# Fillers at the start of a graph kernel read a tile zeroed by VectorE, nine of them instead of five

## The chip, the cores and the metric

The kernel runs on the 8 cores of one Trainium2 chip, each with its own share of the batch and no talk between them. A core has five engines with a queue of instructions each: TensorE (PE, its weight loads PEld), VectorE (DVE), ScalarE (ACT), GpSimd (POOL) and SyncE (SP, which issues the DMAs here). The metric is the device time in microseconds of the slowest of the eight cores.

## The reference, cut to what matters

Four graph layers run on `x` (128 graphs, 128 nodes, 256 features) with an adjacency matrix per graph; each is followed by a residual sum and a layer norm. The first is a gated graph network of three steps, the other three are attention over the neighbours.

```python
A = (adj != 0).astype(x.dtype)
for i in range(3):                                   # layer 0, gated
    m = jnp.einsum('bnd,de->bne', h, weight[i])
    aggr = jnp.einsum('bst,bsd->btd', A, m)
    h = _gru_cell(aggr, h, w_ih, w_hh, b_ih, b_hh)
x = _layernorm(x + h)
...
h = (x @ proj_kernel + proj_bias)                    # layer 1, 8 heads; 2 and 3 have one
logit = jax.nn.leaky_relu(lf + ls, negative_slope=0.2)
attn = jax.nn.softmax(jnp.where(G == 1, logit, NEG_INF), axis=2)
x = _layernorm(x + jnp.einsum('bijh,bjhc->bihc', attn, h))
```

## The kernel before

Each core takes 16 graphs, in eight pairs. The gated layer is done pair by pair and step by step: `agg` (features summed over the neighbours), `gates_h` and `gates_u` (the gates' products with the old state and with the sum, each product in three passes of split weights `whh_hi`, `whh_lo`, `wc_hi`, `wc_lo`), and `turn` (back to nodes). The three attention layers run in five streams between these.

A planner writes one list of steps for each engine, and the engines work through their lists in that order, held by semaphores alone. Ahead of the first gates the weights are prepared. A "fold" (`panel`, L807) multiplies a step's weight `wT` with one gate's `w_ih`: four products of 128x256 in f32, which the profile counts as eight passes. Three folds (one for each gate: `below<-in_wih` is the first gate's weight, the two `xn<-in_wih` the second and third) stand on PE before the first gates. ACT and DVE split each fold's result (`wc_hi`, `wc_lo`), and split `w_hh` as it lands (`whh_hi` L1038 on ACT, `whh_lo` L1189 on DVE, from the loads `y<-in_whh`, `below<-in_whh`). The first gates (L789 to L791) wait for `whh_split` and for the split of the first pair's features. SP issues the loads in the order of `LOADS`: `wT_0`, three `wih`, `xT_0`, `vectors`, three `whh`, and then the rest.

Where the plan leaves PE idle, `keep_warm` puts in fillers: products of a 128x128 tile with itself, into `node_bank`, which nobody reads (L847). Ahead of the first `agg` they multiply the f32 identity `ident`, which POOL makes (a memset, then a select) and announces by `ident_ready`; later ones take a bf16 copy. One f32 filler is two passes. How many go before the first fold is worked out from the planned start of that fold and `IDENT_READY`: five here. DVE's first step, `consts`, waits for `ident_ready` too and makes small selection tiles (L1158 to L1166).

Of the kernel before, what the change touches and what calls it, by code (L numbers as in the profile page):

```python
# [23 lines left out]
P = 128  # L24
# [84 lines left out]
CONSTS = 4300  # L109
SMALL_PRODUCT = 56  # L110
IDLE_PRODUCT = 213
IDENT_READY = 1600

LEAN = [[1513265, 4656678, 173881], [16253, -13034, 2244641], [-1367378, 2152529, 2588646], [-1797917, 882177, 36488], [607023, -1428411, -2147343], [629068, -2124745, 1911906], [3590359, 1646090, -778489], [-673060, 2050164, 367366], [-669447, 1013920, 369190]]
PAIR_LEAN = [1245610, -3436, 1408674, -2018956, -2771778, 1233468, 1088886, -1244905]
# [15 lines left out]
def node_taken(k):  # L131

    kind, g = NODE[k - 1]
    return [(("act" if kind == "turn" and SLOTS[g][1] < LAYERS - 1 else "dve", (kind, g)), LAT), (("pe", (kind, g)), 0)]
# [229 lines left out]
def keep_warm(orders, done, T):  # L364

    out, end, k = [], 0, 0
    for part in orders["pe"]:  # L370
        start = done["pe", part] - T["pe", part][0]
        n = int(FILL * (start - end) / (SMALL_PRODUCT if k else IDLE_PRODUCT))
        if not end:

            n = int((start - IDENT_READY) / (2 * IDLE_PRODUCT))
        if n and (not k or max(done[t] for t, _ in node_taken(k)) + LAT <= end):
            out.append(("fill", k, n))
        out.append(part)
        end, k = done["pe", part], k + (part[0] in ("agg", "turn"))
    orders["pe"] = out  # L380
# [15 lines left out]
def make_schedule():  # L396
# [23 lines left out]
    for _ in range(len(T)):  # L420
# [5 lines left out]
        for u, _ in followers[t]:  # L426
            missing[u] -= 1
            if not missing[u]:
                ready[u[0]][u] = max(done[b] + lag for b, lag in T[u][1])
    keep_warm(orders, done, T)  # L430
    return orders, max(done.values())


def graph_layers(nc, t, out):
# [8 lines left out]
    with ExitStack() as ctx:  # L443
        def sb(name, shape, dt=F32):
            return ctx.enter_context(nc.sbuf_tensor(name, shape, dt))
# [4 lines left out]
        def sem(name):  # L450
            return ctx.enter_context(nc.semaphore(name))
# [31 lines left out]
        bi, bh, b_col, *a_sides = (vectors[:, lo:hi] for lo, hi in zip(ends[:-1].tolist(), ends[1:].tolist()))  # L483
        a_cols = {m + 1: a.rearrange("p (c w) -> p c w", c=KC) for m, a in enumerate(a_sides)}
        ident = sb("ident", [P, P])
        ident_b = sb("ident_b", [P, P], BF16)
        pick16 = sb("pick16", [6 * H, 2 * H])
        pick2 = sb("pick2", [6, 2])
# [73 lines left out]
        raw_pT = {1: as_weights(prob[1][1]), 2: as_weights(result[0]), 3: as_weights(result[1])}  # L562


        ident_ready = sem("ident_ready")

        dve_wrote, pool_wrote = sem("dve_wrote"), sem("pool_wrote")
        weight_in = {m: sem(f"weight_in_{m}") for m in LOADS if "x" not in m and "adj" not in m}
# [217 lines left out]
        def _(pe):  # L786
# [49 lines left out]
            def fill(k, n):  # L836

                if k:
                    kind, last = NODE[k - 1]

                    pe.wait_ge(u_ready if kind == "agg" else turn_drained, last + 1)
                    pe.wait_ge(consts_done, 1)
                else:
                    pe.wait_ge(ident_ready, 1)
                eye = ident_b if k else ident
                for _ in range(n):
                    pe.matmul(node_bank[:, 0:P], eye[:], eye[:], start=True, stop=True)  # L847

# [297 lines left out]
        def _(dve):  # L1146
            wrote = [0]

            def settle(instruction):

                wrote[0] += 1
                instruction.then_inc(dve_wrote, 1)
                dve.wait_ge(dve_wrote, wrote[0])

            def consts():

                dve.wait_ge(ident_ready, 1)
                dve.memset(sel16[:], 0.0)  # L1158
                dve.memset(sel2[:], 0.0)
                dve.tensor_copy(ident_b[:], ident[:])  # L1160
                dve.tensor_tensor(pick16[:], ident[0:6 * H, 0:2 * H], ident[0:6 * H, 2 * H:4 * H], ALU.add)
                settle(dve.tensor_tensor(pick2[:], ident[0:6, 0:2], ident[0:6, 2:4], ALU.add))
                dve.tensor_tensor(pick16[:], pick16[:], ident[0:6 * H, 4 * H:6 * H], ALU.add)
                settle(dve.tensor_tensor(pick2[:], pick2[:], ident[0:6, 4:6], ALU.add))
                dve.tensor_copy(sel16[0:6 * H], pick16[:].unsqueeze(2).to_broadcast([6 * H, 2 * H, P]))
                dve.tensor_copy(sel2[0:6], pick2[:].unsqueeze(2).to_broadcast([6, 2, P])).then_inc(consts_done, 1)  # L1166
# [130 lines left out]
            def attend(q, j, phase):  # L1297
# [56 lines left out]
                if kind == "A" and layer == 3:  # L1354
# [6 lines left out]
                    for k in range(n):  # L1361
                        norm_part(q, 3, k, y[s])
                    norm_stats(q, 3)

            stages = {"consts": consts, "biases": biases, "heads": heads, "whh": split_whh, "centre": centre, "panel": panel, "xsplit": split_x,
                      "edges": find_edges, "negs": masks, "agg": aggregate, "gates_u": before_n, "gru": new_state, "turn": turn,
                      "norm0": first_norm, "att": attend}
# [53 lines left out]
```

## Time and profile before

| what | value |
|---|---|
| time before, median of 3 | 416.77 us |
| time of the profiled execution | 416.77 us |
| its span (slowest core, core 7) | 415.0 us |
| spans of the eight cores | 412.4 to 415.0 us |
| PE busy | 404.0 us (97%) |
| PE's share of the chain that ended last | 94% |

The span goes from the first to the last instruction of a core; the execution's time is 1.77 us longer. One of the three runs took 457.43 us; the other two lie at 416.64 and 416.77 us. Busy time of PE counts a pass whose end is modelled, so a full row doesn't say at which pace PE works: the distance from one pass to the next does.

### The profile page before, as it was taken

The page shows a single profiled execution, that of the slowest core. Times are in us where ns is not written, and L with a number is a line of the kernel's source. Part 1 is how long each engine was busy: PE and PEld are TensorE (multiplying, and loading weights), DVE is VectorE, ACT ScalarE, POOL GpSimd, SP SyncE. Part 2 cuts the span into 40 slices and gives each one's busy share as a digit, 9 for nine tenths or more (in the row PEclk, how much of TensorE's full clock was granted, in tenths as well). Part 3 has the DMA queues.
Part 4 walks back from the last instruction along what each step waited for, and adds up shares of the span by engine and source line. Part 5 has one row for each costly group of instructions (what it writes and reads, how often), then busy time and mean ns, then how long its engine had stood idle before and what let it go on. Part 6 is the DMA issues. An engine that isn't in the chain of part 4 may idle for free.

```text
span 415.0 us, 10091 instructions; the slowest of 8 cores (412.4 to 415.0 us)
## 1 busy us (share of the span) xinstructions
PE 404.0 (97%) x3708; PEld 381.9 (92%) x3708; DVE 264.8 (64%) x676; ACT 274.8 (66%) x792; POOL 178.3 (43%) x425
## 2 busy tenths in 40 slices
PE   7999999999999999999999999999999999999993
PEld 6999999999999999999999999999999998889992
DVE  3776434765665667686646766774576567758873
ACT  2354424346788856757768866458775969999783
POOL 1052315233428244835524444651554413616665
PEclk9999999999999999999999999999999999999997
DMA  6830000110100000220000000000000000000002
GB/s 182 261 130 2 2 0 2 39 27 12 55 2 1 2 2 21 62 67 9 2 25 2 2 2 0 27 2 2 2 0 28 2 0 2 3 2 2 3 2 101
DMA packets 6815, 11.26 MB, mean 27 GB/s; under 512 B 880, under 2 KB 2288, under 8 KB 6768
## 3 DMA queue, kind: packets, MB, share of 16 engines
q1 hardware_dynamic: 6768, 10.63, 8.3%
q8 instruction: 30, 0.49, 0.5%
q14 instruction: 17, 0.14, 0.1%
HBM read 8.53 MB, written 2.10 MB: 26 GB/s over the span
## 4 chain that ended last, share of the span: by engine, by line
PE 94%; DVE 2%; DMA 2%; issue 1%; SPq 0%; POOL 0%; POOLq 0%; ACT 0%; DVEq 0%
PE gates_rz L789 11%; PE gates_rz L791 11%; PE gates_rz L790 11%; PE gates_ih L789 6%; PE gates_ih L790 5%; PE gates_ih L791 5%; PE node_bank L865 5%; PE node_bank L847 5%; PE att_bank L807 5%; PE att_bank L1002 3%; PE att_bank L1027 3%; PE att_bank L789 3%; PE att_bank L791 2%; PE att_bank L790 2%; PE node_bank L917 2%; PE att_bank L949 2%
## 5 line engine op out<-in xcount | busy, mean ns | idle before, releaser
L709 POOL TENSOR_TENSOR hn<-h_feat,tr 128x256 f32<-128x256 f32 x48 | 36.1, 752 | 70.9 <-ACT tr L1078 70.5
L789 PE MATMUL gates_rz<-h_hi,whh_hi 128*128 128x256 f32 x192 | 57.6, 300 | 0.5 <-issue 0.5
L789 PE MATMUL gates_rz<-u_hi,wc_hi 128*128 128x256 f32 x192 | 56.6, 295 | 0.0
L791 PE MATMUL gates_rz<-u_hi,wc_lo 128*128 128x256 f32 x192 | 53.7, 279 | 0.0
L791 PE MATMUL gates_rz<-h_hi,whh_lo 128*128 128x256 f32 x192 | 53.6, 279 | 0.0
L790 PE MATMUL gates_rz<-u_lo,wc_hi 128*128 128x256 f32 x192 | 53.6, 279 | 0.0
L790 PE MATMUL gates_rz<-h_lo,whh_hi 128*128 128x256 f32 x192 | 53.6, 279 | 0.0
L1107 ACT ACTIVATE prob<-prob,mtop 128x128 f32<-128x128 f32 x128 | 49.6, 392 | 2.8 <-DVE mtop L1317 2.7
L1251 DVE SCALAR_TENSOR_TENSOR hn<-tr,hn 128x256 f32<-128x256 f32 x48 | 22.8, 476 | 40.3 <-ACT hn L1073 40.2
L1067 ACT ACTIVATE tr<-gates_rz,half_b 128x256 f32<-128x256 f32 x48 | 22.7, 473 | 36.2 <-PE gates_rz L791 35.0
L789 PEld LDWEIGHTS gates_rz<-h_hi,whh_hi 128*128 128x128 f32 x192 | 36.2, 188 | 1.6 <-issue 1.6
L1317 DVE TENSOR_REDUCE mtop<-prob 128x4 f32<-128x512 f32 (+2 forms) x50 | 28.3, 573 | 13.5 <-ACT prob L1102 13.2
L789 PEld LDWEIGHTS gates_rz<-u_hi,wc_hi 128*128 128x128 f32 x192 | 36.1, 188 | 0.5 <-issue 0.4
L790 PEld LDWEIGHTS gates_rz<-u_lo,wc_hi 128*128 128x128 f32 x192 | 36.4, 189 | 0.1
L790 PEld LDWEIGHTS gates_rz<-h_lo,whh_hi 128*128 128x128 f32 x192 | 36.4, 189 | 0.0
L791 PEld LDWEIGHTS gates_rz<-h_hi,whh_lo 128*128 128x128 f32 x192 | 36.3, 189 | 0.0
L791 PEld LDWEIGHTS gates_rz<-u_hi,wc_lo 128*128 128x128 f32 x192 | 36.2, 189 | 0.0
L1259 DVE SCALAR_TENSOR_TENSOR hn<-tz,hn 128x256 f32<-128x256 f32 x48 | 21.9, 455 | 21.4 <-POOL hn L709 21.4
L1078 ACT ACTIVATE tr<-hn,vectors 128x256 f32<-128x256 f32 x48 | 24.5, 510 | 13.1 <-DVE hn L1252 13.0
L727 POOL TENSOR_SCALAR veps<-mv 128x2 f32<-128x2 f32 (+1 forms) x36 | 7.3, 204 | 56.2 <-DVE mv L1286 55.0
L1073 ACT ACTIVATE hn<-gates_ih,half_bh 128x256 f32<-128x256 f32 x48 | 22.8, 474 | 8.8 <-PE gates_ih L791 8.1
L789 PE MATMUL gates_ih<-h_hi,whh_hi 128*128 128x256 f32 x96 | 28.4, 296 | 0.0
(243 smaller groups left out, 1329.9 us busy)
## 6 DMA issues: line engine op xcount, KB each, us to landing
h_feat<-in_xT SPq DMA_DIRECT2D x8, 256.0 KB, 4.5
x_in<-in_x SPq DMA_DIRECT2D x8, 256.0 KB, 5.6
out<-result SPq DMA_DIRECT2D x7, 256.0 KB, 2.0
adj_in<-in_adj SPq DMA_DIRECT2D x8, 128.0 KB, 5.8
y<-in_wT SPq DMA_DIRECT2D x2, 256.0 KB, 5.6
xn<-in_wih SPq DMA_DIRECT2D x2, 256.0 KB, 5.0
y<-in_whh SPq DMA_DIRECT2D x2, 256.0 KB, 7.0
below<-in_wih SPq DMA_DIRECT2D x1, 256.0 KB, 3.9
```

Source lines behind the costliest of these rows:

```text
L709: pool.tensor_tensor(dd[c][:], h_feat[r][:, c, :], nn[c][:], ALU.subtract).then_inc(d_ready[c], 1)
L789: pe.matmul(o, w_hi, x_hi, start=start, stop=False, skip_group_check=True)
L790: pe.matmul(o, w_hi, x_lo, start=False, stop=False, skip_group_check=True)
L791: return pe.matmul(o, w_lo, x_hi, start=False, stop=stop, skip_group_check=True)
L807: last = pe.matmul(bank[:, dc * D:(dc + 1) * D], w_step[:, kc, dc * P:(dc + 1) * P], w_gate[:, kc, :], start=(kc == 0), stop=(kc == KC - 1))
L1067: act.activation(tr[c][:], bank3(gates_rz[c], 2)[:, 0, :], ACT.Tanh, bias=half_b[:, c:c + 1], scale=0.5)
L1073: act.activation(hn[c][:], bank3(gates_ih[c], 2)[:, 1, :], ACT.Identity, bias=half_bh[:, 2 * KC + c:2 * KC + c + 1], scale=0.5).then_inc(r ...
L1078: act.activation(nn[c][:], pre[c][:], ACT.Tanh, bias=bi[:, 2 * KC + c:2 * KC + c + 1]).then_inc(n_ready[c], 1)
L1107: last = act.activation(e, e, ACT.Exp, bias=mtop[s][u % 2][:, h:h + 1], accum_out=zsum1[s][:, u // 2, HU * (u % 2) + h:HU * (u % 2) + h + 1])
L1251: settle(dve.scalar_tensor_tensor(pre[c][:], tr[c][:], 1.0, hn[c][:], ALU.add, ALU.mult))
L1259: dve.scalar_tensor_tensor(dd[c][:], tz[c][:], 1.0, dd[c][:], ALU.add, ALU.mult).then_inc(e_ready[c], 1)
L1317: dve.tensor_reduce(mtop[s][u % 2][:, 0:w], prob[s][u % 2][:, 0:w, :], AX.X, ALU.max, negate=True).then_inc(mtop_ready[s], 1)
```

## The change

A tile `blank` is zeroed by DVE as the first thing in `consts`, ahead of the wait for `ident_ready`, and announced by a semaphore of its own. The f32 fillers (all that stand ahead of the first `agg`, ten products before and fourteen now) wait for that and read `blank`. Those ahead of the first fold are nine, given by a constant.

```diff
-IDENT_READY = 1600
+FIRST_FILLERS = 9
...
         if not end:
 
-            n = int((start - IDENT_READY) / (2 * IDLE_PRODUCT))
+            n = FIRST_FILLERS
...
+        blank = sb("blank", [P, P])
...
-        ident_ready = sem("ident_ready")
+        ident_ready, blank_ready = sem("ident_ready"), sem("blank_ready")
...
                 else:
-                    pe.wait_ge(ident_ready, 1)
-                eye = ident_b if k else ident
+                    pe.wait_ge(blank_ready, 1)
+                eye = ident_b if k else blank
...
             def consts():
 
+                dve.memset(blank[:], 0.0).then_inc(blank_ready, 1)
                 dve.wait_ge(ident_ready, 1)
```

PE from its first instruction to the first gates, before; a row is an instruction with its count, `below` and `xn` hold the raw gate weights and `y_0` is the step's weight:

```order
L847 MATMUL node_bank<-ident 128x128 x5
L807 MATMUL att_bank<-below,y_0 128x256 x4
L807 MATMUL att_bank<-xn,y_0 128x256 x4
L847 MATMUL node_bank<-ident 128x128
L807 MATMUL att_bank<-xn,y_0 128x256 x4
L847 MATMUL node_bank<-ident 128x128 x2
L789 MATMUL gates_rz<-h_hi,whh_hi 128x256
```

The same stretch of PE now:

```order
L848 MATMUL node_bank<-blank 128x128 x9
L808 MATMUL att_bank<-below,y_0 128x256 x4
L808 MATMUL att_bank<-xn,y_0 128x256 x4
L848 MATMUL node_bank<-blank 128x128
L808 MATMUL att_bank<-xn,y_0 128x256 x4
L848 MATMUL node_bank<-blank 128x128 x2
L790 MATMUL gates_rz<-h_hi,whh_hi 128x256
```

Four more fillers stand ahead of the first fold, the fillers read another tile, and the rest stands as it stood. DVE's first instructions, before:

```order
L1158 MEMSET sel 128x1024 [waits ident_ready]
L1159 MEMSET sel 128x128
L1160 CAST ident_b<-ident 128x128
L1161 TENSOR_TENSOR pick<-ident 48x16
L1162 TENSOR_TENSOR pick<-ident 6x2
```

And now:

```order
L1158 MEMSET blank 128x128
L1160 MEMSET sel 128x1024 [waits ident_ready]
L1161 MEMSET sel 128x128
L1162 CAST ident_b<-ident 128x128
L1163 TENSOR_TENSOR pick<-ident 48x16
```

One memset stands ahead of the wait that was DVE's first.

## Rows read from the trace of the kernel before

**Rows 1.** The page: granted clock in 40 slices; chain that ended last, by engine.

```profile
PEclk9999999999999999999999999999999999999997
...
PE 94%; DVE 2%; DMA 2%; issue 1%; SPq 0%; POOL 0%; POOLq 0%; ACT 0%; DVEq 0%
```

**Rows 2.** Spans and mean granted clock of four of the cores.

```profile
core 1: 412.7 us, clock 0.997
...
core 5: 412.4 us, clock 0.995
core 6: 413.6 us, clock 0.995
core 7: 415.0 us, clock 0.995
```

**Rows 3.** PE's waits, whole span, core 7: total us, times, longest.

```profile
PE node_bank L847 <- POOL ident L689: 1.5, 1, 1.5
PE att_bank L807 <- DMA below<-in_wih: 1.2, 1, 1.2
PE att_bank L1016 <- DVE below L1328: 0.6, 1, 0.6
```

**Rows 4.** Timeline of PE, core 7: start us, us, operation [idle before it, and releaser].

```profile
1.51 2.50 PE L847 MATMUL node_bank<-ident 128*128 128x128 f32 x10 [1.51 <-POOL ident L689]
5.19 3.75 PE L807 MATMUL att_bank<-below,y 128*128 128x256 f32 x8 [1.18 <-DMA below<-in_wih]
8.73 3.15 PE L807 MATMUL att_bank<-xn,y 128*128 128x256 f32 x8
...
11.94 1.89 PE L807 MATMUL att_bank<-xn,y 128*128 128x256 f32 x8
13.67 0.61 PE L847 MATMUL node_bank<-ident 128*128 128x128 f32 x4
14.03 0.37 PE L789 MATMUL gates_rz<-h_hi,whh_hi 128*128 128x256 f32 x1
```

**Rows 5.** Two stretches, core 7: length, PE busy (count), granted clock, DMA share, GB/s.

```profile
5.50:8.50 3.00, 3.00 (x8) 1.00 0.74 235
12.00:13.50 1.50, 1.50 (x9) 1.00 1.02 365
```

**Rows 6.** Timeline of PE, core 5.

```profile
4.51 2.58 PE L807 MATMUL att_bank<-below,y 128*128 128x256 f32 x8 [0.49 <-DMA below<-in_wih]
6.93 1.89 PE L807 MATMUL att_bank<-xn,y 128*128 128x256 f32 x8
...
12.09 0.36 PE L789 MATMUL gates_rz<-h_hi,whh_hi 128*128 128x256 f32 x1 [0.88 <-DVE whh_lo L1189]
```

**Rows 7.** Timeline of PE, core 1.

```profile
8.21 1.89 PE L807 MATMUL att_bank<-xn,y 128*128 128x256 f32 x8
...
12.25 0.36 PE L789 MATMUL gates_rz<-h_hi,whh_hi 128*128 128x256 f32 x1
```

**Rows 8.** Timeline of PE, core 6: the last pass of the fillers, and the first gate.

```profile
3.59 0.42 PE L847 MATMUL node_bank<-ident 128*128 128x128 f32 x1
...
13.12 0.36 PE L789 MATMUL gates_rz<-h_hi,whh_hi 128*128 128x256 f32 x1
```

**Rows 9.** Timeline of POOL, core 7: its memset of the identity's tile.

```profile
0.72 0.20 POOL L688 MEMSET ident<- 128x128 f32 x1 [0.29 <-POOLq L1414]
```

**Rows 10.** Timeline of DVE, core 7.

```profile
1.74 0.91 DVE L1158 MEMSET sel<- 128x1024 uint32 x1 [1.74 <-POOL ident L689]
2.62 0.17 DVE L1159 MEMSET sel<- 128x128 uint32 x1
...
9.61 0.69 DVE L1212 TENSOR_TENSOR wc_lo<-att_bank,wc_hi 128x512 fp32r<-128x512 f32 x1 [4.88 <-ACT wc_hi L1048]
```

**Rows 11.** Chain that ended last, core 5, 3 to 13 us: start us, us, what.

```profile
3.51 7.06 DMA y<-in_whh
```

**Rows 12.** The three loads of `whh`, core 6.

```profile
DMA to landing us min/median/max: 7.7/7.9/8.1
```

**Rows 13.** The same, core 7.

```profile
DMA to landing us min/median/max: 6.7/7.3/8.2
```

## The prediction

> **What bounds the kernel now.** I read the page first. PE holds 94% of the chain that ended last [rows 1], and the list of what PE waited for shows only a handful of entries: the three longest are 1.5, 1.2 and 0.6 us [rows 3]. So after the start PE runs through its list nearly without a gap, and a microsecond saved before the first gates is a microsecond of the span, unless a later wait takes it back. The first two of those waits are in the stretch that the change touches: PE idle until 1.51 us for the identity, and again from 4.01 (1.51 + 2.50) to 5.19 us for the first gate weight [rows 4].
>
> Next I read PE's timeline of that stretch for its pace. In the third fold, eight passes go from 11.94 to 13.67 us: 1.73 / 8 = 0.216 us a pass. In the first, eight go from 5.19 to 8.73: 3.54 / 8 = 0.443 us a pass [rows 4]. The same instruction is twice as slow early on. The granted clock doesn't say so: it reads 1.00 for 5.5 to 8.5 us as for 12.0 to 13.5, with 8 passes in 3.0 us there and 9 in 1.5 us here [rows 5], and the slices of the page show nothing at the left end either [rows 1]. [...] The second fold of core 7 and the filler behind it tell when. Its 3.15 us end at 11.88, where the next fold's 11.94 follows a filler that takes 0.22; so its passes are spread over about 2.99 us. With x slow passes, 0.443 x + 0.216 (8 - x) = 2.99, x = 5.55, and the rise is at 8.73 + 5.55 × 0.443 = 11.19 us, 6.00 us after the folds began.
>
> The other cores show the same with another moment. Core 5 has its folds at 4.51 and 6.93 [rows 6]: 2.42 us for eight passes, so 3.04 slow ones, and the rise at 5.86, 1.35 us after its folds began. These two are the extremes of the eight. The spans follow: the first gate starts at 14.03 on core 7, 13.12 on core 6, 12.25 on core 1, 12.09 on core 5 [rows 4, 6 to 8], and span less first gate is 400.97, 400.48, 400.45 and 400.31 [rows 2]. So cores differ by when their first gate starts, apart from 0.5 us more that core 7 loses later.
>
> **The change part by part.** *Earlier fillers.* POOL's memset starts at 0.72 us [rows 9], and I take that for DVE's too, whose list opens with the new memset. DVE's memset of 128x128 took 0.17 us and that of 128x1024 took 0.91 us, both on words of the same size [rows 10]; the first is the same shape, so I take 0.17 and keep 0.91 as the far end. From POOL's identity to PE's first filler there is about 0.05 us; fillers then start at 0.72 + 0.17 + 0.05 = 0.94 us instead of 1.51 (1.68 at the far end). On DVE the memset is hidden: its next instruction waits until 1.74 us anyway [rows 10]. Were that cover gone, `consts` would end 0.17 us later, and DVE idles 4.88 us behind it.
>
> *Four more fillers.* Ten passes begin at 1.51 and the tenth at 3.59 [rows 4, 8]: 2.08 / 9 = 0.231 us a pass at the lower clock. Eighteen passes from 0.94 let the first fold begin at 0.94 + 18 × 0.231 = 5.10 us. On core 7 the weights are there at about the same time (its fold began at 5.19), so nothing is lost; on core 5 (4.51) the fold begins 0.6 us later if the clock is still low. With the far end of the memset the fold begins at 5.84. On the other side, if the clock rises during the fillers they end earlier, and PE waits for the weights as now: no loss.
>
> *The rise.* Now PE works without a gap from 0.94 us to the folds. Over the eight cores the rise came 1.35 to 6.00 us after the start of the work that ran on unbroken; I take the same from 0.94 us, so 2.3 to 6.9 us. That is the assumption of the sum, and it is bounded below by no move at all (a rival).
>
> *What it is worth.* At the higher clock throughout, a fold takes 8 × 0.216 = 1.73 us; from the second fold of core 1, all at the higher clock, to its first gate it is 12.25 - 8.21 = 4.04 us [rows 7]. So the first gate would come 5.77 us after the start of the folds, and each slow pass adds 0.443 - 0.216 = 0.227 us. For core 7: folds from 5.19, slow until 6.94 at the latest, (6.94 - 5.19) / 0.443 = 3.95 slow passes, 0.90 us: first gate at 5.19 + 5.77 + 0.90 = 11.86 instead of 14.03.
>
> *What is late next.* The split of `whh`. On core 5 PE already waits 0.88 us for it: the first `whh` load is issued at 3.51, takes 7.06 us, and the gate starts at 12.09, which is 1.52 us after that landing at 10.57 [rows 6, 11]. So a first gate can't be earlier than landing + 1.52. The shortest of the three `whh` loads, which I take for the first issued, needs 6.7 us on core 7 and 7.7 on core 6 [rows 12, 13]: floors of 3.51 + 6.7 + 1.52 = 11.73 and 3.51 + 7.7 + 1.52 = 12.73.
>
> *The sum.* Core 7: 11.86 + 400.97 = 412.8. Core 6: 12.73 + 400.48 = 413.2. Core 1: about 11.8 + 400.45 = 412.3. Core 5: 412.4 as before. The slowest is 413.2, bound by a load, so of the 2.2 us that core 7 gains the execution keeps 415.0 - 413.2 = 1.8. The profiled execution took 416.77 us with a span of 415.0, 1.77 around it, and it equals the median of the runs. So 413.2 + 1.77 = 415.0 us, 0.4% less.
>
> [...]
>
> **The rivals.** *A. The rise moves, as above:* 415.0 us; bounds from 414.1 (every first gate near 11.9 and 400.4 behind it) to 415.9 (a first `whh` load as slow as the slowest on core 7, 8.2 us: gate at 13.23, and core 7's 400.97 behind it).
>
> *B. The zeroed fillers do nothing for the clock.* Then the rise still counts from the folds, 1.35 to 6.00 us behind 5.1 to 5.2 us, and the slowest core rises at 11.2 as before: 416.8 us, between 416.5 and 417.0. For it: rows show only fillers of an identity, no all-zero operand. Against it: core 5 rose 1.35 us after its folds began, core 7 only after 6.00; ahead of both stood the same ten identity passes, with 0.49 us of idle time behind them on core 5, the shortest of the eight, and 1.18 on core 7 [rows 4, 6]. So those fillers seem to have counted where the gap was short, and an identity is zero but for one number in a row. [...] No row here shows an all-zero operand.
>
> *C. The gain is given back later.* PE is early, and another engine or load is not: core 7 already lost 0.6 us to DVE's copy of an attention result [rows 3]. If a core loses another such wait or two, 0.6 to 1.2 us, the time is 415.6 to 416.3; I put it at 416.2. Against it: core 5, already 1.9 us earlier at its first gate than core 7, has the shortest remainder.
>
> *D. Slower.* The fillers overrun the weights and buy nothing. If DVE's first memset takes the far end, 0.91 us, the folds begin at 5.84 on every core, 0.65 us later than core 7's 5.19; if the clock then rises no earlier either, the time is 416.77 + 0.65 = 417.4 us. It decides from the point where the eighteenth pass begins after the weights are there (5.05 us on core 7) while the rise stays where it was. Against it: the 0.17 us row is the same shape, and the earlier start of unbroken work.
>
> **How the numbers follow.** A 0.74, B 0.13, C 0.08, D 0.05. The forecast is A's, 415.0 us. The range: below A's lower bound lies perhaps 0.04; leaving out B, D and that would be 0.22, over what is allowed, so the upper end takes in B to 416.9. That leaves out D, a little of B and the lower tail, together about 0.11. A measurement of this kernel can tell about 2% from no change, and 2% is 8.3 us: no case reaches it, all of the start up to the first gate being 14 us. So faster by over 2%: 0.01, within: 0.98, slower: 0.01.
>
> **What would show it.** In the changed kernel's profile, PE's first filler near 0.94 us (memset), first fold near 5.1 with no idle time before it (count), passes of the first fold at 0.22 us on some cores and none of the second at 0.44 on any (rise), first gates between 11.7 and 12.8 with an idle PE ahead of some, released by DVE's `whh_lo` (what is late next), and spans of 412.3 to 413.2 closer together than now. If the second folds are still slow on some core, B holds; if first gates are early and the spans aren't, C; folds from 5.8 would be D's first half. The prediction is wrong if the rise depends on something else than unbroken work, or if some other core's loads are a microsecond later in that execution.

## The result

The changed kernel is slower: 437.75 us in the median (437.35 to 438.37) against 416.72, a ratio of 1.0506, 95% interval 1.0485 to 1.0526. A few executions of the kernel before, and one each of five versions below, ran at 440 to 478 us with one die far behind and its two pairs of cores unequally, a disturbance that comes without the change too (by an estimate it is the lowered clock described next, held for other lengths of time: at 478.12 us core 5 has a mean clock of 0.810 and a span of 476.3 us, some 1.15 times the usual one); ratios, ranges and counts leave those out.

The page after, granted clock in 40 slices and the chain by engine, as in [rows 1]:

```profile
PEclk9888888878888888999999999999999999999997
...
PE 95%; DMA 2%; DVE 1%; SPq 1%; issue 0%; POOL 0%; ACT 0%; POOLq 0%; DVEq 0%
```

PE bounds the kernel as before, but from the second slice to the sixteenth the clock row no longer reads 9. The cores, as in [rows 2]:

```profile
core 0: 412.7 us, clock 0.998
core 1: 412.3 us, clock 0.996
core 2: 435.5 us, clock 0.926
core 3: 435.6 us, clock 0.923
core 4: 435.8 us, clock 0.923
core 5: 434.1 us, clock 0.928
core 6: 435.4 us, clock 0.927
core 7: 435.8 us, clock 0.926
```

Two cores have just the spans that were forecast, six are 22 us longer. Stretches of core 5 (length, PE busy and count, granted clock, DMA share, GB/s); the clock is the first number behind the count:

```profile
9.70:10.70 1.00, 1.00 (x7) 1.00 0.85 280
10.70:11.70 1.00, 1.00 (x7) 0.81 1.02 276
12.00:90.00 78.00, 78.00 (x542) 0.81 0.14 45
...
171.40:172.40 1.00, 1.00 (x10) 0.81 0.00 0
172.50:173.50 1.00, 1.00 (x11) 1.00 0.00 0
```

And one of core 0, which stayed at the full clock:

```profile
12.00:90.00 78.00, 77.96 (x628) 1.00 0.20 53
```

At 10.7 us, between two stretches, core 5's clock goes from 1.00 to 0.81, and at about 172.4 us it comes back: 161.7 us at the lower clock. In the same 78 us core 0 does 628 passes and core 5 does 542, so work takes 628 / 542 = 1.159 times as long there (between the same two instructions of the program, at 14 and 170 us on core 5, it is 155.9 us against 134.6 on core 0, or 1.158), and the loss is 161.7 × (1 - 542 / 628) = 22.1 us; the spans of cores 5 and 0 differ by 21.4. That is the whole result. Cores 2, 3, 4 and 7 lose a little more, since their clock falls to half once, here core 7:

```profile
92.80:96.20 3.40, 3.40 (x18) 0.50 0.02 3
```

The start itself went nearly as forecast. PE on core 7 and on core 1, to be laid beside [rows 4] and [rows 7]:

```profile
1.04 3.69 PE L848 MATMUL node_bank<-blank 128*128 128x128 f32 x18 [1.04 <-DVE blank L1158]
4.89 1.97 PE L808 MATMUL att_bank<-below,y 128*128 128x256 f32 x8 [0.16 <-DMA below<-in_wih]
6.92 1.97 PE L808 MATMUL att_bank<-xn,y 128*128 128x256 f32 x8
...
12.50 0.39 PE L790 MATMUL gates_rz<-h_hi,whh_hi 128*128 128x256 f32 x1 [1.09 <-DVE whh_lo L1191]
```

```profile
5.04 2.60 PE L808 MATMUL att_bank<-below,y 128*128 128x256 f32 x8
7.48 1.89 PE L808 MATMUL att_bank<-xn,y 128*128 128x256 f32 x8
...
11.58 0.36 PE L790 MATMUL gates_rz<-h_hi,whh_hi 128*128 128x256 f32 x1
```

Core 7's first fold runs at the fast pace (0.216 us from one pass to the next) from its first pass, core 1's from its middle; both second folds are fast, as they are on the other six cores, and the first gates come at 12.50 and 11.58 us instead of 14.03 and 12.25.

### The profile page after: what moved, and what is told of

Same layout as the page of the kernel before. It is cut to its first block, busy times and chain, and to the rows that moved or that the text cites. A ratio compares the mean times of both kernels' runs of the same rounds, so it can differ in the third digit from the quotient of the medians.

```text
span 435.8 us, 10108 instructions; the slowest of 8 cores (412.3 to 435.8 us)
## 1 busy us (share of the span) xinstructions
PE 426.0 (98%) x3716; PEld 402.9 (92%) x3716; DVE 265.0 (61%) x677; ACT 276.3 (63%) x792; POOL 177.6 (41%) x425
## 4 chain that ended last, share of the span: by engine, by line
PE 95%; DMA 2%; DVE 1%; SPq 1%; issue 0%; POOL 0%; ACT 0%; POOLq 0%; DVEq 0%
PE gates_rz L790 12%; PE gates_rz L792 11%; PE gates_rz L791 11%; PE gates_ih L790 6%; PE gates_ih L792 6%; PE gates_ih L791 6%; PE node_bank L866 5%; PE node_bank L848 5%; PE att_bank L1003 3%; PE att_bank L808 3%; PE att_bank L1028 3%; PE att_bank L790 3%; PE node_bank L918 2%; PE att_bank L792 2%; PE att_bank L791 2%; PE att_bank L950 2%
## 5 line engine op out<-in xcount | busy, mean ns | idle before, releaser
L790 PE MATMUL gates_rz<-h_hi,whh_hi 128*128 128x256 f32 x192 | 60.1, 313 | 0.6 <-issue 0.5
L790 PE MATMUL gates_rz<-u_hi,wc_hi 128*128 128x256 f32 x192 | 58.6, 305 | 0.0
L792 PE MATMUL gates_rz<-h_hi,whh_lo 128*128 128x256 f32 x192 | 55.7, 290 | 0.0
L791 PE MATMUL gates_rz<-h_lo,whh_hi 128*128 128x256 f32 x192 | 55.7, 290 | 0.0
L790 PEld LDWEIGHTS gates_rz<-h_hi,whh_hi 128*128 128x128 f32 x192 | 38.8, 202 | 2.2 <-issue 2.0
L790 PEld LDWEIGHTS gates_rz<-u_hi,wc_hi 128*128 128x128 f32 x192 | 38.8, 202 | 0.5 <-issue 0.4
L791 PEld LDWEIGHTS gates_rz<-h_lo,whh_hi 128*128 128x128 f32 x192 | 39.0, 203 | 0.0
L791 PEld LDWEIGHTS gates_rz<-u_lo,wc_hi 128*128 128x128 f32 x192 | 38.9, 203 | 0.1
L792 PEld LDWEIGHTS gates_rz<-h_hi,whh_lo 128*128 128x128 f32 x192 | 38.9, 203 | 0.0
L792 PEld LDWEIGHTS gates_rz<-u_hi,wc_lo 128*128 128x128 f32 x192 | 38.7, 202 | 0.0
L1074 ACT ACTIVATE hn<-gates_ih,half_bh 128x256 f32<-128x256 f32 x48 | 22.7, 473 | 11.4 <-PE gates_ih L792 10.9
```

The costliest lines, as they stand in the source:

```text
L790: pe.matmul(o, w_hi, x_hi, start=start, stop=False, skip_group_check=True)
L791: pe.matmul(o, w_hi, x_lo, start=False, stop=False, skip_group_check=True)
L792: return pe.matmul(o, w_lo, x_hi, start=False, stop=stop, skip_group_check=True)
L1074: act.activation(hn[c][:], bank3(gates_ih[c], 2)[:, 1, :], ACT.Identity, bias=half_bh[:, 2 * KC + c:2 * KC + c + 1], scale=0.5).then_inc(r ...
```

## The experiments

What separates the six cores from the two? Not the pace of a core's own folds. Core 0, which was spared, runs its first fold at the fast pace from its first pass:

```profile
4.80 1.89 PE L808 MATMUL att_bank<-below,y 128*128 128x256 f32 x8
```

Core 5, which was not, begins it with one or two slow passes (2.08 us from its start to the next fold's, so (2.08 - 1.73) / 0.227 = 1.5 of them):

```profile
5.14 2.25 PE L808 MATMUL att_bank<-below,y 128*128 128x256 f32 x8
7.22 1.89 PE L808 MATMUL att_bank<-xn,y 128*128 128x256 f32 x8
```

In the experiments I counted the cores of every execution on record whose mean clock is 0.92 to 0.93 with a span of 433.7 to 436.6 us; cores 0 and 1, 2 and 3, 4 and 5, 6 and 7 always went together, and the other pairs of the same execution stayed at 0.99. "Lowered" below means that. The changed kernel was lowered in all 7 executions on record (the seventh took 436.59 us), on 50 of 56 cores.

**How many, how early, what data.** Two causes were on trial. T1: the lowered clock comes when nearly all cores are at the fast pace before their first fold, and so run their folds fast at the same time, whatever the fillers read. T2: it comes when a core at the fast pace goes from fillers that multiply almost nothing to dense folds; an identity is almost as empty as zeros, so T2 has 435 to 438 us for the first run as well. First the count alone, on the kernel before:

```diff
-            n = int((start - IDENT_READY) / (2 * IDLE_PRODUCT))
+            n = 9
```

> The kernel before with nine identity fillers ahead of the first fold instead of five; start at 1.51 us and tile as before. [...] T1 expects rises at 4 to 7.5 us and 435 to 438 us. [...] Theory T3 (only zeros do it, since an all-zero operand is told apart): no lowered clock, 414.8 to 416 us.

Measured: 416.48, 437.13, 437.63 and 436.29 us; lowered in 3 of 4 executions, on 8 of 32 cores. So neither the zeros nor the earlier start are needed (T3 falls); fewer cores were lowered, perhaps because of the chip (e9 below). In the profiled execution none was, though cores 0, 4 and 6 ran at the full pace from the identity into their folds (on core 0 eight passes from 5.46 to 7.19 us).

```diff
-FIRST_FILLERS = 9
+FIRST_FILLERS = 5
```

> The changed kernel with five fillers instead of nine: the early start and the zeroed tile alone, with the gap to the first weights back (about 1.7 us). T1 and T2: without unbroken work the rises come during the folds as before (6 to 11 us), no lowered clock, 416 to 417.5 us. T3: the zeroed operands bring the lowered clock, 435 to 438 us.

Measured: 416.83 us, ratio 1.0002 (0.9992 to 1.0012), lowered in none of 10 executions. Core 2 of its profile:

```profile
1.04 2.50 PE L848 MATMUL node_bank<-blank 128*128 128x128 f32 x10 [1.04 <-DVE blank L1158]
5.25 3.75 PE L808 MATMUL att_bank<-below,y 128*128 128x256 f32 x8 [1.71 <-DMA below<-in_wih]
8.79 3.02 PE L808 MATMUL att_bank<-xn,y 128*128 128x256 f32 x8
```

Zeros alone do nothing where a gap follows and the folds begin at the slow pace (3.54 us for the first eight passes, 5.25 to 8.79).

```diff
-                dve.memset(blank[:], 0.0).then_inc(blank_ready, 1)
+                settle(dve.memset(blank[:, 0:P:2], 1.3333333))
+                dve.memset(blank[:, 1:P:2], -3.3333333).then_inc(blank_ready, 1)
```

> The changed kernel with nine fillers that read a tile whose columns alternate between 1.333 and -3.333 (two memsets, fillers start about 0.1 to 0.2 us later) instead of zeros. T1: rises at 4 to 7 us as in the changed kernel and 435 to 438 us. T2 and T3: the fillers carry work already, nothing steps up from empty, no lowered clock, 414.5 to 416 us.

Measured: 416.16 us, ratio 0.9987 (0.9977 to 0.9997), lowered in none of 10 executions. Core 1 of its profile:

```profile
1.16 3.69 PE L848 MATMUL node_bank<-blank 128*128 128x128 f32 x18 [1.16 <-DVE blank L1159]
5.12 1.97 PE L808 MATMUL att_bank<-below,y 128*128 128x256 f32 x8 [0.27 <-DMA below<-in_wih]
...
12.51 0.36 PE L790 MATMUL gates_rz<-h_hi,whh_hi 128*128 128x256 f32 x1 [1.30 <-DVE whh_lo L1192]
```

That is the same picture as core 7 of the changed kernel, fillers of 3.69 us and a first fold at the fast pace from its first pass, with other data and no lowered clock. T1 falls: the early rise alone isn't the cause. PE also stood idle for 1.30 us ahead of the dense gates here, with the granted clock at 1.00, and the core wasn't lowered behind that pause.

```diff
-FIRST_FILLERS = 9
+FIRST_FILLERS = 0
```

> The changed kernel with no filler ahead of the first fold. The rises come 1.4 to 7 us after the folds began, none before 6.5 us. T1, T2 and T3 all expect no lowered clock; the slowest core loses up to one slow fold more than before: 416.8 to 418.5 us. A lowered clock here would speak against all three.

Measured: 416.68 us, ratio 0.9997 (0.9987 to 1.0007), lowered in none of 9. The first fillers of the kernel before were worth nothing measurable; the loss that I gave for leaving them out was too high.

**Which property of the data, and where it stands.** One memset of another value; if it matters how little the fillers' operand changes from column to column, T2 has 435 to 438 us for a constant as well:

```diff
-                dve.memset(blank[:], 0.0).then_inc(blank_ready, 1)
+                dve.memset(blank[:], 1.3333333).then_inc(blank_ready, 1)
```

> The changed kernel with its tile set to 1.333 throughout instead of 0.0; same start, same nine fillers. [...] Theory T2b (the value zero is what counts, products that aren't zero are work): no lowered clock, 415 to 416.5 us. T1 (early rises alone) expected 435 to 438 of the alternating tile too.

Measured: 415.94 to 438.01 us; lowered in 5 of 10 executions, on 10 of 80 cores. That lies between zeros and alternating columns (e6 and e7, on the same chip): that the products aren't zero seems to help, but isn't enough.

```diff
                     pe.wait_ge(blank_ready, 1)
+                    pe.wait_ge(ident_ready, 1)
```

> The changed kernel with its fillers held until the identity is ready as well, so nine zeroed fillers from about 1.5 us: the kernel with nine identity fillers but for the data. T2: 435 to 438 us, with as many or more cores at the lowered clock as the identity (2 to 4 of 8 in three executions of four). T3s (the start 0.5 us earlier decides, which also ends the fillers before the weights): few or no cores lowered, 415 to 417 us in most executions.

Measured: 436.78 us in the median, lowered in 5 of 6 executions, on 14 of 48 cores (the one that was profiled had none, 415.53 us). That is near the identity's 8 of 32 from the same start, so zeros and an identity are much alike (on two chips, so only roughly), and the earlier start may add to it. T3s in its strong form falls.

```diff
...
+                for i in range(n):
+                    if not k and i == 5:
+                        pe.wait_ge(busy_ready, 1)
+                    eye = ident_b if k else (blank if n > 5 and i < 5 else busy)
...
```

(`busy` is the tile of alternating columns, set by two more memsets behind that of `blank`.)

> The changed kernel with five zeroed fillers and then four of the alternating tile, that tile also between the folds. T2: what is read just ahead of the folds, when cores have risen, is dense, so there is no step: no lowered clock, 415.5 to 416.6 us. T2c (any zeroed operand in the first microseconds does it): 435 to 438 us.

Measured: 416.29 us, ratio 0.9987 (0.9977 to 0.9997), lowered in none of 9. The mirror, `busy` first and `blank` from the sixth filler, where T2 has 435 to 438 us in most executions:

> The mirror of it: five fillers of the alternating tile, then four zeroed ones right ahead of the first fold; the alternating tile between the folds. [...] T2d (the total of zeroed work before the folds counts): fewer cores lowered than in the changed kernel, possibly none, 415.5 to 437 us.

Measured: 415.65 to 437.9 us; lowered in 4 of 10 executions, on 10 of 80 cores. So what stands right ahead of the folds matters (T2c falls), and more of it may be worse: four zeroed fillers made 4 of 10 executions, nine on the same chip (e6) 5 of 6.

**The same chip, more of it, and the way out.** The changed kernel itself again:

> The changed kernel itself once more, so that it runs on the same chip as the three others of this call. All theories: the lowered clock again, 435 to 438.5 us in nearly every execution, on 6 or 8 of 8 cores as before; fewer cores would say that the count of lowered cores depends on the chip and can't be compared between calls.

Measured: 437.05 us, ratio 1.0485 (1.0469 to 1.0501), lowered in 4 of 4, on 20 of 32 cores. The slow time repeats, the number of cores doesn't, so counts of cores are compared only among versions that ran together on one chip.

T2 has all 8 cores lowered in every execution with twelve fillers, 5 to 6 us behind the start of the folds and so at 11 to 12 us:

```diff
-FIRST_FILLERS = 9
+FIRST_FILLERS = 12
```

> The changed kernel with twelve zeroed fillers instead of nine; first fold at 5.9 to 6.6 us. [...] T6 (what counts is that the folds run early and close together, not the step): the folds are 1 to 1.5 us later, fewer cores lowered than with nine, 416 to 437 us.

Measured: 437.13 us, lowered in 6 of 6, on 34 of 48 cores: no fewer than nine of them (20 of 32), against T6. In pairs of cores that is 17 of 24 after 10 of 16, no clear rise, and not the 8 of 8 of T2. Core 3, timeline and then stretches:

```profile
1.04 5.44 PE L848 MATMUL node_bank<-blank 128*128 128x128 f32 x24 [1.04 <-DVE blank L1158]
6.32 1.89 PE L808 MATMUL att_bank<-below,y 128*128 128x256 f32 x8
8.05 1.89 PE L808 MATMUL att_bank<-xn,y 128*128 128x256 f32 x8
```

```profile
8.20:10.20 2.00, 2.00 (x12) 1.00 1.02 309
10.30:12.00 1.70, 1.70 (x8) 0.81 1.03 331
```

The fold that began 1.2 us later than nine fillers allow was followed by the lowered clock at 10.2 to 10.3 us, not at 11 to 12: 4 us behind the first fold here, 5.5 on core 5 of the changed kernel. The delay that I expected isn't fixed: on the 20 lowered cores of the three profiled executions (the changed kernel, its repeat, this one) the clock falls 4.0 to 5.7 us behind the start of the first fold, and 9.7 to 10.9 us after the core's first instruction.

The same twelve with the alternating tile:

> Twelve fillers of the alternating tile: the same as the twelve zeroed ones but for the data (start 0.13 us later). T2: no lowered clock, 416 to 417.5 us, since first gates are about 1 us later than with nine. T1 and T6: as the twelve zeroed fillers.

Measured: 415.93 us, ratio 0.9983 (0.9974 to 0.9992), lowered in none of 9, and faster than I had put it. And eight of them:

> Eight fillers of the alternating tile, so that they end at about 4.9 us, when the first weights come, instead of 5.1 to 5.7. T2: no lowered clock; a version that may beat both kernels: 415.7 to 416.2 us, 0.1 to 0.3% below the kernel before. Rival: the first gates are bound by the load of the first w_hh anyway, so no better than nine of them, 416.0 to 416.4 us.

Measured: 415.87 us, ratio 0.9981 (0.9972 to 0.9989), lowered in none of 11: a version 0.9 us faster than the kernel before, clear of noise.

**Idle time in place of zeros.** The gap is a wait ahead of the first fold, with the alternating tile and then with zeros. T2 in its plain form takes idle time to be as empty as zeros, and so has the lowered clock with both, 435 to 439 us behind the alternating tile:

```diff
+                    if i == 0:
+                        pe.wait_ge(weight_in["wih_2"], 16)
```

> Nine fillers of the alternating tile, and the first fold held until the third gate's weight is in too (7 to 8.5 us), so that PE stands idle for 2 to 3 us between dense fillers and dense folds, both after the rise on most cores. [...] T2z (it takes work on an empty operand, idle time isn't the same, or the gap lets the clock fall first): no lowered clock, 416 to 419 us.

> The same gap behind nine zeroed fillers. T2 plain: lowered clock as in the changed kernel, 437 to 440 us. T2z with the immediate neighbourhood deciding (zeros right ahead of the folds): none, 416 to 419 us. Lowered here and not behind the dense fillers would say that what the fillers carried still counts some 2 us later.

Measured: 419.44 us, ratio 1.0071 (1.0054 to 1.0088), and 419.63, ratio 1.0075 (1.006 to 1.009); lowered in none of 4 and none of 4. Core 0 behind the zeros:

```profile
5.50:8.90 3.40, 0.40 (x2) 1.00 0.84 208
8.95:12.30 3.35, 3.35 (x10) 0.50 0.88 294
12.40:20.00 7.60, 7.60 (x55) 1.00 1.02 333
```

The granted clock fell to 0.50 at 8.9 us, 0.4 us behind the start of the first fold here; on every core of this execution the folds ran at the slow pace (0.43 us from one pass to the next on this core) from their third pass at the latest. So the pair doesn't tell idle time from zeros, as it was meant to; what it does show is that nine zeroed fillers were harmless in these 4 executions, where the folds behind them came to the slow pace so early. Behind the dense fillers core 2 of the profiled execution kept the full clock (1.00): idle for 1.79 us, then the first fold's eight passes from 6.95 to 8.78 us, and it wasn't lowered. One core is too little to clear idle time.

Last, one dense filler behind nine zeroed ones (`i < 9` of ten in the edit above):

> Nine zeroed fillers and a tenth that reads the alternating tile, so dense work comes 0.2 to 0.45 us ahead of the folds. T2 (a step up from empty): the step is only moved ahead by one filler, so the lowered clock, 436 to 438.5 us; if what matters were the operand read right before the first fold, none, 415.7 to 416.6 us.

Measured: 415.59 to 438.09 us, lowered in 3 of 10 executions, on 10 of 80 cores. Neither answer: behind one dense filler of 0.2 to 0.4 us it is rarer than in the changed kernel (all of 11 executions, though not on this chip), and behind four (e7) it is gone.

## Why the prediction was wrong

Its steps, one by one. *Earlier fillers:* they start at 1.04 us, forecast 0.94; DVE's memset took the 0.17 us of the row that I chose, but started 0.1 us later. *Four more fillers:* no cost, as forecast; core 7's first fold waited 0.16 us for its weight, core 1's began at 5.04. *The rise:* held; core 1's first fold took 2.44 us, so (2.44 - 1.73) / 0.227 = 3.1 slow passes and a rise at 6.4 us, inside 2.3 to 6.9; the other cores have at most two slow passes, and no second fold is slow. No row shows the lower clock that the sum speaks of: the column reads 1.00 through slow passes as well [rows 5], and what the rows show is the pace, 0.443 and then 0.216 us a pass, so the clock was an estimate from it. A later run bears it out: on core 2 of e14 the granted clock is 0.50 from 8.4 to 12.0 us, and its first fold's eight passes go from 8.41 to 11.98 us, 0.446 us each, where the slow ones of before took 0.443. Rival B, that zeros do nothing for the rise, is out. *What is late next:* held; core 7 waits 1.09 us for `whh_lo`.

*The sum* is where it failed. It put the unchanged remainder of before, 400.3 to 401.0 us, behind the first gate: that is, it took the clock behind the rise as settled. On cores 0 and 1 that held (412.7 - 12.04 and 412.3 - 11.58, both 400.7). On the other six the remainder is some 423 us (core 7: 435.8 - 12.50), because the clock goes to 0.81 for 162 us. No rival had that, so the range ended at 416.9. Rival D, the only one that was slower, looked for its price in DVE's memset. (A's upper bound is also added up wrongly: 13.23 + 400.97 + 1.77 is 416.0, not 415.9, and C's upper end is 416.2, not 416.3; neither matters here.)

What the runs show in its place: the lowered clock comes when fillers of zeros, of an identity or of one constant run right up to folds that run at the fast pace (0.216 us a pass) from their first passes or nearly so, in some executions or in all (5 of 10 with the constant, 3 of 4 with nine of the identity, 11 of 11 with the nine zeroed fillers of the changed kernel). With alternating columns it is gone: none of 39 executions with four or more fillers of alternating columns right ahead of the folds, and on one chip 6 of 6 with twelve zeroed fillers against none of 9 with twelve alternating ones. With a gap it is gone too: none of 19 with five fillers or none, none of 4 with a gap behind nine zeroed ones. There the folds also began at the slow pace, so gap and pace aren't told apart. And these conditions raise the odds, no more: core 0 of the changed kernel and cores 0, 4 and 6 of the profiled e1 met them and were spared, while cores 5 and 6 of the changed kernel were lowered behind a first fold that began with one or two slow passes.

A sudden step in what the array does, from almost nothing to dense work at full pace, fits the clear cases. It fits the graded ones only in part: it had the lowered clock as the rule for one constant and for one dense filler behind nine zeroed ones, where 5 and 3 of 10 executions showed it. What calls the clock down, and why one pair of cores goes and another doesn't, no run shows.

Dense work on all eight cores ran without it in the profile of the kernel before: from 20 to 400 us PE is busy for 377.5 to 378.7 of the 380 us on every core, with the granted clock at 1.00 on all of them. Where it comes, it comes by pairs of cores, and on core 5 it ends at 172.4 us while PE works on. The zeroed fillers that bring it on were harmless with a gap behind them (none of 10 in e2, none of 4 in e14).

A smaller error stood behind the lost clock. Without the lowered clock the gain is 0.5 us (nine dense fillers) or 0.9 us (eight) and not 1.8. The slowest core in the profile of the eight is core 5 with a span of 413.8 us. Its first gate, and two waits of PE that follow later:

```profile
12.35 0.36 PE L790 MATMUL gates_rz<-h_hi,whh_hi 128*128 128x256 f32 x1 [0.65 <-DVE whh_lo L1192]
```

```profile
PE node_bank L918 <- DVE h_feat L1265: 0.4, 1, 0.4
PE att_bank L790 <- DVE xT_lo L1308: 0.3, 1, 0.3
```

The first gate is where it was forecast; the remainder is 413.8 - 12.35 = 401.45 us against 400.31 on core 5 before. The two waits, which core 5 didn't have before, are 0.7 of these 1.1 us, and over all cores the remainder is 400.4 to 401.7 us against 400.2 to 401.0. So part of the gain is given back, which is rival C at a size of about 1 us.

## What to carry to other kernels

Look at what warming fillers multiply: on this kernel twelve fillers of alternating columns instead of zeros, two memsets in place of one, made the difference between 0.2% faster and 5% slower. Whether other data does as well, no run shows. After any change to what runs at the start, read the granted clock of every core over the whole span before reading waits; the 22 us here came with no new wait that could explain them, and the clock row showed them at once. Where all cores come to full pace at a new moment, a clock that is lost later belongs among the rivals, with a price.

## What the runs showed of the hardware that was not expected

On the 20 lowered cores of three profiled executions the granted clock has a level of 0.81, which comes 4.0 to 5.7 us behind the start of the first fold and goes by pairs of cores. It ends while PE works on: it lasts 158.6 to 162.0 us there, with a spell of 3.4 us at 0.50 within it on some, and the same within 0.02 us on both cores of a pair. On core 5 of the changed kernel work takes 1.159 times as long at that level as on core 0, less than 1 / 0.81 = 1.23, and not all passes alike: on cores 0 and 5 of the changed kernel, from 12 to 90 us, the median distance from one pass to the next goes from 0.216 to 0.263 us in the folds (1.22 times) and from 0.118 to 0.133 us in the gates (1.13 times). Fillers ahead of the first weights were worth nothing measurable as they stood: with none, the ratio was 0.9997 (0.9987 to 1.0007).
